# Three evictions moved ahead of the distances of taps 3 and 4 on ScalarE

**Trace summary.** How to read it: one execution, slowest core, us unless ns; L and a number is a source line. 1 busy time by engine, 2 the same in 40 slices (tenths; PEclk the granted TensorE clock), 3 DMA queues, 4 the chain that set the end, 5 groups by cost and what they waited for, 6 DMA issues and landing times.

```text
span 87.1 us, 2199 instructions; the slowest of 8 cores (85.6 to 87.1 us)
## 1 busy us (share of the span) xinstructions
PE 78.7 (90%) x920; PEld 52.8 (61%) x920; DVE 46.7 (54%) x119; ACT 38.2 (44%) x80; POOL 29.2 (34%) x53
## 2 busy tenths in 40 slices
PE   5948999999999999999999889968999997999950
PEld 5935985535554523335577778943898996945510
DVE  0000487699999999990016757542254666520320
ACT  4202137496799305000228555545954537424030
POOL 7500069978995599707700600000000000000000
PEclk9999999999999999999999999999999999999998
DMA  1999920160000000000000000000000000000022
GB/s 21 243 132 306 274 80 7 29 70 0 0 11 0 0 0 0 8 0 4 0 0 0 0 0 11 0 0 0 8 0 0 8 0 0 8 0 0 0 60 60
DMA packets 2286, 2.91 MB, mean 33 GB/s; under 512 B 1168, under 2 KB 1424, under 8 KB 2276
## 3 DMA queue, kind: packets, MB, share of 16 engines
q1 hardware_dynamic: 2132, 2.68, 13.6%
q10 hardware_dynamic: 144, 0.09, 0.4%
HBM read 2.49 MB, written 0.28 MB: 32 GB/s over the span
## 4 chain that ended last, share of the span: by engine, by line
PE 76%; DVE 8%; DMA 6%; ACT 3%; issue 2%; SPq 0%; DVEq 0%; ACTq 0%
PE bank L868 75%; DMA win<-in_win 6%; DVE x L799 1%; DVE kept L797 1%; DVE st L818 1%; DVE st L802 1%; PE bank L1066 1%; ACT prod L523 1%; ACT prod L607 1%; ACT hid L531 1%; DVE st L826 1%; DVE st L827 1%; DVE st L825 1%; DVE st L821 1%; ACT prod L650 1%
## 5 line engine op out<-in xcount | busy, mean ns | idle before, releaser
L868 PE MATMUL bank<-clock_zeros 128*128 128x128 f32 x110 | 17.0, 306 | 1.0 <-DVE clock_zeros L662 1.0
L868 PE MATMUL bank<-near_diff,turn_c 64*64 64x512 f32 x60 | 16.6, 594 | 0.0
L868 PE MATMUL bank<-near_sum,turn_c 64*64 64x512 f32 x60 | 16.6, 594 | 0.0
L868 PEld LDWEIGHTS bank<-clock_zeros 128*128 128x128 f32 x110 | 14.9, 212 | 2.6 <-issue 1.2
L868 PEld LDWEIGHTS bank<-near_sum,turn_c 64*64 64x64 f32 x60 | 6.4, 132 | 6.5 <-issue 4.8
L868 PE MATMUL bank<-prod,place_c 128*64 128x512 f32 x40 | 9.2, 600 | 0.0
L776 DVE TENSOR_TENSOR prod<-kept,bank 128x512 f32<-128x512 f32 x12 | 7.8, 678 | 0.0
L868 PE MATMUL bank<-near_sum,place_c 64*64 64x512 f32 x16 | 7.4, 602 | 0.1
L523 ACT ACTIVATE kept<-bank 128x512 f32<-128x512 f32 x12 | 6.8, 594 | 1.4 <-PE bank L868 1.4
L523 ACT ACTIVATE prod<-bank 128x256 f32<-128x256 f32 (+1 forms) x12 | 5.1, 422 | 5.3 <-PE bank L868 4.4
L868 PE MATMUL bank<-projp,turn_c 64*64 64x512 f32 x16 | 7.3, 605 | 0.0
(11 more groups left out here) (168 smaller groups left out, 130.2 us busy)
## 6 DMA issues: line engine op xcount, KB each, us to landing
late_w<-in_late SPq DMA_DIRECT2D x1, 720.0 KB, 7.8
spec_c<-in_spec SPq DMA_DIRECT2D x1, 416.0 KB, 7.0
win<-in_win SPq DMA_DIRECT2D x2, 198.0 KB, 4.2
turn_c<-in_turn SPq DMA_DIRECT2D x1, 256.0 KB, 5.8
img<-in_img SPq DMA_DIRECT2D x1, 256.0 KB, 6.6
out<-prod SPq DMA_DIRECT2D x2, 128.0 KB, 2.3
border<-border_scratch SPq DMA_DIRECT2D x2, 72.0 KB, 2.6
front_w<-in_front ACTq DMA_DIRECT2D x1, 89.0 KB, 3.9
```

The lines of the kernel that those rows point to most:

```text
L868: mm = lambda o, l, rhs, start=True, stop=True: pe.matmul(o, l, rhs, start=start, stop=stop, skip_group_check=True)
```

**Starting point.**

| what | value |
|---|---|
| median of 3 runs | 88.81 us (88.79 to 88.84) |
| the profiled execution | 88.91 us |
| its span on the slowest core (core 4) | 87.1 us |
| spans of the 8 cores | 85.6 to 87.1 us |
| granted TensorE clock, mean of core 4 | 0.996 |
| TensorE matmul, busy | 78.7 us, 90% |
| VectorE, busy | 46.7 us, 54% |
| ScalarE, busy | 38.2 us, 44% |
| GpSimd, busy | 29.2 us, 34% |
| share of TensorE in the chain that ended last | 76% |

**Task.**

```python
theta = np.pi * jax.nn.sigmoid(_conv(h, w1, b1))
cos_t, sin_t = jnp.cos(theta)[..., 0], jnp.sin(theta)[..., 0]
tan_feat = _oriented_pool(x, cos_t, sin_t)
nor_feat = _oriented_pool(x, -sin_t, cos_t)

def _oriented_pool(x, vx, vy):          # LENGTH = 9, half = 4
    for t in range(-half, half + 1):
        acc = acc + _bilinear_sample(x, yy + t * vy, xx + t * vx)
    return acc / LENGTH
r = jax.nn.relu(_conv(context, wr, br))
w = jax.nn.sigmoid(_conv(r, we, be))
```

**Modification.** ScalarE copies out the sums 0, 1 and 2, where it copied out sum 0 alone, before it waits for the first hat and computes the distances of taps 3 and 4. The other nine copies follow as before. No instruction is added or removed, and all dummy matmuls stay.

```diff
             far(1)
             far(2)
-            keep(0)
+            for s in range(3):
+                keep(s)
             act.wait_ge(S("hats_made"), 1)
             far(3)
             far(4)
-            for s in range(1, KEPT):
+            for s in range(3, KEPT):
                 keep(s)
                 if s == SIDE_FROM:
                     act.wait_ge(S("side_t_made"), 1)
```

**After the run.** Run time went down by 0.56%.

The kernel after the change takes 88.33 us where the kernel before takes 88.80 us on the same chip, each the median of 4 runs. One of the four runs after the change took 101.2 us, with granted clocks of 0.81 on two cores of one die; the ratio leaves it out (the others took 88.23, 88.26 and 88.39 us). The ratio is 0.9944, with a 95% interval of 0.9924 to 0.9963: faster by 0.56%, or 0.50 us, where the medians differ by 0.47 us. The profiled execution took 88.26 us (before 88.91).

A forecast was written before the change was run, and what follows sets the result against it. The prediction took TensorE to bound the kernel: 88.81 us, less 0.51 for tile 6's late start, plus 0.0 for the later distances, gives 88.3 us, with a range of 88.1 to 88.65.

The forecast's parts named there:

- The rival of the forecast: TensorE waiting for VectorE: copy of tile 2 delays distances, products 0.67 us later, 89.5 us; chance of slower 0.06.

**Why the prediction was right.**

The forecast was 88.3 us (88.1 to 88.65), and 88.33 us was measured, 0.47 us less than before.

- **TensorE sets the time, and it was held up once, by 0.51 us.** The forecast read that of the 19 sums ("tiles", counted from 0) tile 6 started 1.37 us behind tile 5, where the pace is 0.86, and so 0.51 us late. It does follow at 0.86 us after the change, and TensorE's stretch from tile 4 to the gate shrank from 27.34 to 26.78 us. That is 0.05 us more than the 0.51; it lies behind the start of tile 6 (25.11 to 25.06 us up to the gate).
- **The cause is the bank of tile 2.** The forecast said that tile 6 waits for ScalarE's copy of tile 2, which stood behind the distances of taps 3 and 4. This is the main cause of the outcome, and it was shown by itself: with sums 0 and 1 alone copied early, so that the copy of tile 2 ended near 18.62, the kernel took 88.26 us; with one idle copy of 0.61 us put in front of it, so that it ended near 19.30, tile 6 started 1.41 us behind tile 5 again and the kernel took 89.12 us, with the copy of tile 1 and VectorE's hats as early as in the faster kernel. Of the 0.86 us between these two kernels, 0.53 lie in TensorE's stretch from tile 4 to the gate (26.85 and 27.38 us) and 0.29 at a later ScalarE instruction. The Trainium skill (Perfetto Trace Analysis, section Optimizing Tensor Performance, Matmuls) asks that independent groups of matmuls rotate through different banks of PSUM, so that the copy of one lies under the matmuls of the next. The trace agrees and adds the order in which the copies are made: with the same eight banks in the same rotation, a copy that stood behind 0.77 us of other work in ScalarE's queue cost 0.51 us.
- **The later distances cost the kernel nothing, but not for the reason given.** VectorE turns ScalarE's distances into hats, the first step of its weights. The forecast made the distances 0.67 us later and VectorE 0.1 us late at most, since it came to the hats of taps 3 and 4 only at 18.98 us. Measured from tile 4, the hats started at 1.79 us instead of 1.77. But VectorE had come so late because it waited for the copy of tile 1, up to 18.84 us, and the change makes that copy earlier too. With that copy alone moved the hats start at 1.59 us, so the later distances did cost VectorE 0.20 us, and the forecast had not seen the gain of 0.18 us that offset it. Neither reaches the end, as VectorE has a reserve: with four sums ahead the hats came 0.86 us later and TensorE's stretch stayed at 26.78 us; with five ahead they came 1.72 us later, TensorE waited before tiles 17 and 18, and the kernel took 89.00 us. The rival of the forecast, 89.5 us for products that come 0.67 us later, has a mechanism that exists, but its price was wrong: a delay of 0.86 us still cost nothing.
- **What TensorE gains goes through to the end.** Nearly: of 0.56 us up to the gate 0.50 us are seen in the ratio. In the profiled execution 0.10 us of it went into a longer wait between VectorE and TensorE at 58.14 us, 0.29 instead of 0.20 us. This wait is 0.29 us on two cores of the kernel before and on three after the change, and 0.20 us on the others, so it depends on which core is the slowest and not on the change.
- **What the forecast left unsaid.** It placed the copies of tiles 1 and 2 in ScalarE's idle time, as if both had to move. Moving the copy of tile 1 alone gave the same time, 88.26 us: it takes just so much work from behind the distances that the copy of tile 2 ends in time, with nothing to spare (tile 6 started 0.89 us behind tile 5 instead of 0.86).

**What to carry to other kernels.**

Where a tuned matmul stream goes through a few PSUM banks, look at the distance between the starts of neighbouring groups: where one is longer than its neighbours, look up which bank that group takes and when the copy that frees it ended. Then ask only when that copy has to end, and what else on the copying engine can wait: here one copy more ahead of the distances (beside that of tile 0, which stood there already) brought 0.5 us, two or three more brought about the same, and with four more the kernel was slower than with none. An idle engine's reserve is read from the time between its result and the instruction that takes it, but at every taker: here the tightest was a bank that a product frees, with 0.91 us, and not the sums at the image's sides, with 1.09 us. And where an engine is free only at some moment, look at what held it until then: the same change may move that too.

**What the runs showed of the hardware.**

One more ScalarE instruction, whose result nobody reads, together with the tile in SBUF that it writes, changed the start of another one 33 us later: the root at the first normalisation began at 51.78 us instead of 51.49 us, though its operand from TensorE was there at the same time, and 0.3 us of the kernel's time went with it. All eight cores show it (1.35 us of idle time before the root, and 1.04 us on all eight in each kernel without the addition). Whether the instruction or the tile did it, and how, is open. In an experiment that adds an instruction the chain has to be followed to its end before the whole difference is put down to the edit.

The cores do not come to the same matmul at the same time. In the kernel before, tile 6 started at 17.99 us on core 1 and at 19.44 us on core 4, and their spans are 85.6 and 87.1 us: the difference of 1.45 us at tile 6 is nearly all of the difference of 1.5 us at the end. Which core is the slowest says little about the stage that one looks at.
